# One Trainium2 kernel, two forms of the non-local map: from phi and g, or from the Gram matrix of the image

**Profile.** The page is one execution under the profiler, slowest core; times in us unless marked ns, Lnnn a source line. Parts: engine busy times, 40 slices in busy tenths (PEclk is TensorE's granted clock), DMA queues, the critical chain, the costliest instruction groups (busy, mean ns, idle before and its releaser), DMA issues. The chain is left out here.

```text
span 666.9 us, 19337 instructions
## 1 busy us (share of the span) xinstructions
PE 537.2 (81%) x8202; PEld 381.2 (57%) x8202; DVE 512.1 (77%) x1369; ACT 373.1 (56%) x564; POOL 158.3 (24%) x99
## 2 busy tenths in 40 slices
PE   0253657688999799989998898989997999889876
PEld 0143545366576567656766666666765676545543
DVE  5657758867878887888789788979788878867632
ACT  4415626652677567754885387637865433555242
POOL 0500500260205220431135021612052200221120
PEclk9976658797999999998999899999999999899889
DMA  6570290184018800790049303960185004211012
GB/s 262 91 227 1 41 276 3 65 132 186 2 37 182 258 3 1 203 301 6 3 160 217 132 2 105 176 229 2 23 228 132 2 2 159 74 54 64 31 65 95
DMA packets 80246, 70.63 MB, mean 106 GB/s; under 512 B 67616, under 2 KB 67616, under 8 KB 80032
## 3 DMA queue, kind: packets, MB, share of 16 engines
q1 hardware_dynamic: 80160, 69.39, 37.4%
HBM read 35.83 MB, written 16.78 MB: 79 GB/s over the span
## 5 line engine op out<-in xcount | busy, mean ns | idle before, releaser
L410 POOL TENSOR_TENSOR x_l<-x,x_h 128x1024 f16<-128x1024 f32 x32 | 68.9, 2155 | 87.6 <-ACT x_h L537 86.3
L428 POOL TENSOR_TENSOR x_l<-xs,x_h 128x1024 f16<-128x1024 f32 (+1 forms) x32 | 69.0, 2169 | 77.2 <-ACT x_h L524 77.2
L529 ACT ACTIVATE x<-x,gshift,gscale 128x1024 f32<-128x1024 f32 x32 | 39.6, 1238 | 53.8 <-DVE gshift L863 53.8
L997 DVE SCALAR_TENSOR_TENSOR pg_l<-ps,pg_h 128x512 f16<-128x512 f32 x64 | 43.7, 684 | 32.2 <-ACT pg_h L477 32.2
L477 ACT ACTIVATE pg_h<-ps 128x512 f16<-128x512 f32 x64 | 37.6, 597 | 50.1 <-PE ps L1232 50.1
L1226 PE MATMUL ps<-wpg_h,x_h 128*128 128x256 f16 x256 | 62.3, 282 | 0.0
L1226 PE MATMUL ps<-wpg_l,x_h 128*128 128x256 f16 x256 | 62.1, 281 | 0.0
L1226 PE MATMUL ps<-x_h,a_h 128*128 128x512 f16 x128 | 49.3, 385 | 6.0 <-DVE a_h L1020 5.9
L404 POOL TENSOR_TENSOR rstd<-gv,minus_half 128x2 f32<-128x2 f32 x16 | 11.1, 696 | 168.3 <-DVE gv L827 168.3
L1226 PE MATMUL ps<-mp_h,x_h 128*128 128x32 f16 x768 | 42.1, 179 | 10.5 <-ACT x_h L524 8.9
L1226 PEld LDWEIGHTS ps<-mp_h,x_h 128*128 128x128 f16 x768 | 40.5, 97 | 15.5 <-ACT x_h L524 9.0
(11 more groups left out here) (228 smaller groups left out, 1515.3 us busy)
## 6 DMA issues: line engine op xcount, KB each, us to landing
image<-x_dram SPq DMA_DIRECT2D x16, 1024.0 KB, 7.2
xres<-x_dram SPq DMA_DIRECT2D x16, 1024.0 KB, 8.1
out_dram<-pack SPq DMA_DIRECT2D x16, 512.0 KB, 6.5
out_dram<-ob SPq DMA_DIRECT2D x16, 512.0 KB, 5.2
pack<-pack_dram SPq DMA_DIRECT2D x1, 1280.0 KB, 11.7
pack<-pack_dram SPq DMA_DIRECT2D x1, 939.0 KB, 4.9
xt_h<-x_h SPq DMA_TRANSPOSE x16, 5.5
xt_l<-x_l SPq DMA_TRANSPOSE x16, 5.3
```

The source lines that it names most:

```text
L410: nc.gpsimd.tensor_tensor(x1l[:, i, ct, :], x1[:, i, ct, :], x1h[:, i, ct, :], ALU.subtract).then_inc(pool_gn2.sem, 1)
L428: nc.gpsimd.tensor_tensor(xl[:, k, 0:n], xs[:, k, 0:n], xh[:, k, 0:n], ALU.subtract).then_inc(pool_gn1.sem, 1)
L529: nc.scalar.activation(x1[:, i, ct, :], x1[:, i, ct, :], ACT.Identity, bias=gshift2[:, ct:ct + 1], scale=gscale2[:, ct:ct + 1]).then_inc(a ...
L997: nc.vector.scalar_tensor_tensor(pl[:, 2 * j:2 * j + 2, :].rearrange("p t c -> p (t c)"), ps[:, 4 + j % 2, :], S_PHI / (S_XN * S_W), ph[:, ...
```

**Starting point.**

| | before |
|---|---|
| time, median of 3 runs | 669.43 us (664.61 to 670.17) |
| the profiled execution's own time | 668.72 us |
| its span | 666.9 us |
| mean granted TensorE clock | 0.939 of full speed |
| PE busy | 537.2 us (81%) |
| PE weight load busy | 381.2 us (57%) |
| DVE busy | 512.1 us (77%) |
| ACT busy | 373.1 us (56%) |
| POOL busy | 158.3 us (24%) |
| DMA, share of 16 engines | 37.4% (main queue) |

**Computes.**

```python
def _L1_conv_ref(x, g_w, g_b, theta_w, theta_b, phi_w, phi_b, w_w, w_b, ...):
    g_x = conv1x1(g_w, g_b).transpose(0, 2, 1)
    theta_x = conv1x1(theta_w, theta_b).transpose(0, 2, 1)
    phi_x = conv1x1(phi_w, phi_b)
    f = jnp.einsum('bnc,bcm->bnm', theta_x, phi_x)
    y = jnp.einsum('bnm,bmc->bnc', f / N, g_x)
    w_y = jnp.einsum('oc,bcn->bon', w_w, y.transpose(0, 2, 1)) + w_b
    return batch_norm(w_y) + x

x = x + _L0_conv_ref(_gn(x), ...)
x = x + _L1_conv_ref(_gn(x), ...)
```

**Patch.** The product of phi and g over the positions is written as phi_w X X^T g_w^T, with the terms of the biases. `mat` then comes from the 256x256 Gram matrix X X^T of the normalised image and from its row sums. The image must have its positions on the partitions for that, so both float16 halves of it are transposed by DMA (`turn_x1`, two transposes for each image). `gram` forms high times high (`hh`, parts 0 and 1) and high times low (`hl`, parts 2 and 3); `half_map` multiplies them by the phi weights (and the cross term by the g weights as well), `whole_map` by the g weights, and `sum_rows` makes the bias terms from row sums that ACT accumulates while it normalises the image. Between these products ACT and DVE split the intermediate results into pairs. The orders of ACT, DVE and PE in a slot are adapted to it: `mat_parts` of image p comes later on DVE, and some of the last results use PSUM bank 3 in place of 2.

```diff
-        ph, pl = (sb(f"pg_{i}", [P, NT, C], F16) for i in "hl")
+        x1ht, x1lt = (sb(f"x1t_{i}", [P, CT, NT, P], F16) for i in "hl")
+        hhh, hhl, hlh, tyh = (sb(i, [P, CT, C], F16) for i in ("hh_h", "hh_l", "hl_h", "ty_h"))
+        tl = sb("t_l", [P, CT, P], F16)
+        s16 = sb("s16", [P, CT])
+        s3 = sb("s3", [P, CT, 2, 3], F16)
+        rmask, rx = (sb(i, [3, C], F16) for i in ("rmask", "rx"))
...
+        row_ps = ps[0:3, 7, P:P + C]
+        hh_ps, hl_ps, ty_ps = (ps[:, bank, :].rearrange("p (c o) -> p c o", c=CT) for bank in (4, 5, 2))
...
-        act_l1 = steps("act_l1", ["ph0", "ph1", "ph2", "ph3"])
+        act_l1 = steps("act_l1", ["hh", "hl", "rmask", "tyh"])
...
+            def turn_x1(l, i):
+                if exists(l - 1):
+                    sp.wait_ge(*pe_l1(l - 1, "hl"))
+                sp.wait_ge(*act_gn2(l, "x1h1"))
+                sp.dma_start_transpose(x1ht[:, :, :, :].rearrange("p c t m -> p (c t) m"),
+                                       x1h[:, i, :, :].rearrange("p c n -> p (c n)")).then_inc(x1h_turned, 16)
+                sp.wait_ge(*pool_gn2(l, "x1l1"))
+                sp.dma_start_transpose(x1lt[:, :, :, :].rearrange("p c t m -> p (c t) m"),
+                                       x1l[:, i, :, :].rearrange("p c n -> p (c n)")).then_inc(x1l_turned, 16)
...
+                if lp:
+                    turn_x1(t * PAIR - 3, 1)
...
+                if cv:
+                    turn_x1(t * PAIR - 2, 0)
...
-            def pg_hi(l, j):
...
+            def gram_hi(l):
+                act.wait_ge(*pe_l1(l, "hh"))
                 if exists(l - 1):
...
+                    act.wait_ge(*pe_l1(l - 1, "ty"))
+                nc.scalar.activation(hhh[:, :, :], hh_ps, ACT.Copy, scale=S_G / (S_XN * S_XN)).then_inc(act_l1.sem, 1)
+            def cross_hi(l):
+                act.wait_ge(*pe_l1(l, "hl"))
+                nc.scalar.activation(hlh[:, :, :], hl_ps, ACT.Copy, scale=S_G / (S_XN * S_XN)).then_inc(act_l1.sem, 1)
+            def row_mask(l):
+                act.wait_ge(*pe_l1(l, "row"))
+                nc.scalar.activation(rmask[:, :], row_ps, ACT.Copy, scale=second[:, :]).then_inc(act_l1.sem, 1)
+            def ty_hi(l):
+                act.wait_ge(*pe_l1(l, "ty"))
+                nc.scalar.activation(tyh[:, :, :], ty_ps, ACT.Copy, scale=S_PHI / (N * S_G * S_W)).then_inc(act_l1.sem, 1)
...
-                                     scale=gscale2[:, ct:ct + 1]).then_inc(act_gn2.sem, 1)
+                                     scale=gscale2[:, ct:ct + 1], accum_out=s16[:, ct:ct + 1]).then_inc(act_gn2.sem, 1)
...
-            def pg_lo(l, j):
...
+            def sum_parts(l):
+                dve.wait_ge(*act_gn2(l, "x1s1"))
+                s = s16[:, :].unsqueeze(2).to_broadcast([P, CT, 3])
+                nc.vector.tensor_scalar(s3[:, :, 0, :], s, 1.0 / S_XN, None, ALU.mult).then_inc(vec_l1.sem, 1)
+                dve.wait_ge(*vec_l1(l, "sh"))
+                nc.vector.scalar_tensor_tensor(s3[:, :, 1, :], s, 1.0 / S_XN, s3[:, :, 0, :],
+                                               ALU.mult, ALU.subtract).then_inc(vec_l1.sem, 1)
...
+            def gram_lo(l):
+                dve.wait_ge(*act_l1(l, "hh"))
+                nc.vector.scalar_tensor_tensor(hhl[:, :, :], hh_ps, S_G / (S_XN * S_XN), hhh[:, :, :],
+                                               ALU.mult, ALU.subtract).then_inc(vec_l1.sem, 1)
+            def row_parts(l):
+                dve.wait_ge(*act_l1(l, "rmask"))
+                nc.vector.scalar_tensor_tensor(rx[:, :], row_ps, S_PHI / (N * S_W), rmask[:, :],
+                                               ALU.mult, ALU.subtract).then_inc(vec_l1.sem, 1)
+            def t_lo(l):
+                dve.wait_ge(*act_l1(l, "tyh"))
+                nc.vector.scalar_tensor_tensor(tl[:, :, :], ty_ps[:, :, 0:P], S_PHI / (N * S_G * S_W), tyh[:, :, 0:P],
+                                               ALU.mult, ALU.subtract).then_inc(vec_l1.sem, 1)
...
-            def phi_g(l, i, j, free):
...
+            def gram(l, part, free):
+                if part == 0:
+                    pe.wait_ge(x1h_turned, (l + 1) * 16)
+                if part == 2:
+                    pe.wait_ge(x1l_turned, (l + 1) * 16)
                 if free:
                     pe.wait_ge(*free)
...
-            def g_phi(l, free):
...
+                out, right = (hh_ps, x1ht) if part < 2 else (hl_ps, x1lt)
+                for tile in range(part % 2 * NT // 2, part % 2 * NT // 2 + NT // 2):
+                    for ct in range(CT):
+                        last = nc.tensor.matmul(out[:, ct, :], x1ht[:, ct, tile, :], right[:, :, tile, :],
+                                                start=tile == ct == 0, stop=tile == NT - 1, skip_group_check=True)
+                if part % 2:
+                    last.then_inc(pe_l1.sem, 1)
+            def sum_rows(l, free):
+                pe.wait_ge(*vec_w(0, "btl"))
+                pe.wait_ge(*vec_l1(l, "sl"))
                 if free:
                     pe.wait_ge(*free)
...
+                terms = [((s3[:, ct, 0, :], s3[:, ct, 1, :]), (wpg[0][:, ct, :], wpg[1][:, ct, :])) for ct in range(CT)]
+                without_lo(LHS, row_ps, terms)
+                nc.tensor.matmul(row_ps, half_n[:, :], cb[:, :], start=False, stop=False, skip_group_check=True)
+                with_lo(LHS, row_ps, terms).then_inc(pe_l1.sem, 1)
+            def half_map(l, free):
+                if free:
+                    pe.wait_ge(*free)
+                pe.wait_ge(*act_l1(l, "hl"))
+                for out in range(CT):
+                    at = slice(out * P, (out + 1) * P)
+                    for ct in range(CT):
+                        nc.tensor.matmul(ty_ps[:, out, :], hlh[:, ct, at], wpg[0][:, ct, :], start=out == ct == 0, stop=False,
+                                         skip_group_check=True)
+                pe.wait_ge(*vec_l1(l, "hhl"))
+                for out in range(CT):
+                    at = slice(out * P, (out + 1) * P)
+                    terms = [((hhh[:, ct, at], hhl[:, ct, at]), (wpg[0][:, ct, 0:P], wpg[1][:, ct, 0:P])) for ct in range(CT)]
+                    without_lo(LHS, ty_ps[:, out, 0:P], terms, start=False)
+                    last = with_lo(LHS, ty_ps[:, out, 0:P], terms)
+                last.then_inc(pe_l1.sem, 1)
+            def whole_map(l):
+                terms = [((wpg[0][:, ct, P:C], wpg[1][:, ct, P:C]), (tyh[:, ct, 0:P], tl[:, ct, :])) for ct in range(CT)]
+                pe.wait_ge(*vec_l1(l, "rx"))
+                pe.wait_ge(*act_l1(l, "tyh"))
+                without_lo(RHS, mat_ps, terms)
+                for ct in range(CT):
+                    nc.tensor.matmul(mat_ps, tyh[:, ct, P:C], wpg[0][:, ct, 0:P], start=False, stop=False,
+                                     skip_group_check=True)
+                nc.tensor.matmul(mat_ps, rx[:, P:C], cb[:, 0:P], start=False, stop=False, skip_group_check=True)
+                nc.tensor.matmul(mat_ps, cb[:, P:C], rx[:, 0:P], start=False, stop=False, skip_group_check=True)
+                pe.wait_ge(*vec_l1(l, "tl"))
+                with_lo(RHS, mat_ps, terms).then_inc(pe_l1.sem, 1)
...
+                    gram(p, 0, vec_cv(a, "rl2") if cv else None)
                 if em:
                     gather(t, 1)
                 if lp:
...
+                    gram(p, 1, None)
                 if em:
                     apply_w1(t, 1)
                 if lp:
...
+                    gram(p, 2, vec_cv(a, "rl3") if cv else None)
                 if em:
                     square_norms(t, 1)
                 if gn:
...
                 if em:
                     next_bases(t, 1)
                 if lp:
...
+                    gram(p, 3, None)
+                    sum_rows(p, vec_gn1(g, "grp") if gn else vec_l1(p - 1, "biasa"))
                 if em:
                     round_logits(t, 2)
                 if cv:
-                    rebuild(b, 1, 0, vec_l1(p, "pl2") if lp else vec_cv(a, "rl2"))
+                    rebuild(b, 1, 0, vec_l1(p, "hhl") if lp else vec_cv(a, "rl2"))
                 if lp and cv and not em:
                     result(a - 2, 0, 3, act_out(a - 2, "out2"))
                 if cv:
-                    rebuild(b, 1, 1, vec_l1(p, "pl3") if lp else vec_cv(a, "rl3"))
+                    rebuild(b, 1, 1, act_l1(p, "hl") if lp else vec_cv(a, "rl3"))
                 if lp and cv and em:
                     result(a - 2, 0, 3, act_out(a - 2, "out2"))
                 if lp and not cv:
                     result(a - 2, 0, 2, act_out(a - 2, "out0"))
                 if lp:
-                    g_phi(p, vec_gn1(g, "grp") if gn else vec_l1(p - 1, "biasa"))
+                    half_map(p, vec_x1(a, "x1_2") if cv else None)
                 if lp and not cv:
-                    result(a - 2, 0, 3, act_out(a - 2, "out1"), 2)
+                    result(a - 2, 0, 3, act_out(a - 2, "out1"), 3)
                 if cv:
```

(93 more changed lines are left out.)

53 lines of the change are left out of this document (8 added, 45 removed).

**Estimate beforehand.** It took TensorE, busy for 81% of the span, to bound the kernel where the change acts. Its terms, -24 + 42 + 6 + 16 = +40 us, less about 30 us, led to 678 us, range 655 to 698 us.

**After the run.** Slower: a run takes 7.3% more time than it did.

The changed kernel is slower: 716.08 us median (715.65 to 718.91, four runs) against 669.08 us (four runs, the three of the table above and the profiled one); the ratio of the runs is 1.0725, with a 95% interval of 1.0669 to 1.0781. That is 47 us more, though the removed matmul columns were priced at 24 us.

The account below looks back on a forecast made before the run.

Parts of the forecast that it names:

- 30 us off: Whole kernel: about 30 us given back, as other engines run ahead, existing TensorE waits are swallowed and image a comes forward.
- 24 us less for columns: TensorE's phi, g and product against the Gram form: about 7.5 us per image becomes about 6.0 us, 24 us in all.
- 16 us more for the longer chain: Products and copies behind the Gram matrix: about 2 us more for image a, 16 us in all.
- Image a waits some 5 us more per slot: Before image a's first Gram matmul: a transpose landing 5.5 us after issue delays it some 5 us, 42 us over eight.
- Image p loses under 1 us: Between image p's copy and its Gram matmuls: the transpose costs under 1 us, some 6 us in all.
- image a comes earlier: In the slot's order: less VectorE work brings image a forward, one reason for the about 30 us taken off.

**Why the prediction was right about the direction and wrong about the size.**

The prediction said 678 us, with 655 to 698 us as its range; the measured time is 716.08 us. It named half of the main cause, the wait, and left out the other half, the clock behind it.

The main cause is that the Gram matmuls can't start before the DMA transposes of the normalised image have landed, and that TensorE stands for it and then works at half clock (in a slot in the middle of the execution it stands for 5.71 us, and the granted clock is 0.50 behind that). Two things had to be taken away to bring the time back. With matmuls that nobody reads put where TensorE stands, its granted clock in four such slots, the steady ones, was 1.00 in place of 0.93, and the changed kernel took 700.04 us: 16 us of the 47 are the clock, or some more, as the unread matmuls held up other work at the end. With the transposes not waited for either (the matmuls read the image as it lies) and TensorE kept busy, it took 669.8 us: the other 30 us are the waits. The parts depend on the order in which they are taken away; without the waits first, the time was 687.9 us, 28 us less, and the filling then gave 18 us. And the other way round, the transposes and the waits for them put into the kernel before, with nothing else changed, made it 40 us slower (707.97 us). The traffic of image a's transposes costs nothing that shows: with them left out, the time was 700.65 us, and with them but not waited for 700.4 us. Image p's were never left out, but with all of them issued and none waited for, the kernel so filled was as slow as the one before to 0.4%.

These runs split the prediction's sum in two. It put the waits for both images at 42 + 6 us and took 30 us off, 18 us net; alone they cost 40 us. It put the Gram form itself at 24 us less for columns and 16 us more for the longer chain, 8 us net less; with the same waits in both kernels, the Gram form was 8 us slower (716.08 against 707.97 us). So the steps that failed are the 30 us taken off, the clock put at nothing, and the 24 us for the columns counted in full.

Point by point:

- **TensorE bounds the kernel, so 24 us fewer matmul columns shorten it by 24 us: wrong.** The columns left, but not from the path. With the waits gone and the clock kept up, TensorE's busy time in four steady slots was 250.6 us without the 68 unread matmuls there (an estimate from their 0.215 us pitch), against 257.81 us before, and yet the slots took 286.4 us against 284.1 us. The 128 unread matmuls of the whole kernel (27.5 us by the same pitch) had found room in it. The kernel before was not filled, but its clock in these slots was 0.99, so it had little to gain. What holds image a's part is the time from its last high half to m, the result of the softmax rounds: the copy of m starts 6.0 us after the end of that half in the kernel before (361.11 and 367.15 us), and 6.0 us with the Gram form and no waits (441.09 and 447.05 us). Phi and g filled these 6 us, up to a wait of 0.64 us; the shorter Gram part stands there for 2.26 us. A share of 81% busy did not say that TensorE was the bound in this stretch.
- **Image a waits some 5 us more per slot, 42 us in all: nearly right as a wait.** TensorE stands for 5.71 us where it stood for 1.00 us, 4.7 us more. (By its row that 1.00 us ended not with the high half but with ScalarE's next step, 0.2 us later.) The transpose took 4.5 us to land in all but one of the slots, not 5.5 us.
- **Image p loses under 1 us, 6 us in all: too small.** Its transpose took 6.2 us to land in four slots, in which TensorE stands for 1.4 to 1.9 us; in the last one it stands for 5.76 us, as nothing is left to do meanwhile. Taking its wait away as well took the time from 700.4 to 687.9 us, 12 us.
- **The longer chain costs 2 us for image a: somewhat too large.** From the transposition of m to the next slot's first product it took 9.6 us before (438.87 to 448.46 us) and 10.7 us after (385.05 to 395.75 us), with about as much matmul in it: some 1 us, not 2.
- **About 30 us are given back, because the wait swallows others, the other engines run ahead and image a comes earlier: this step failed in its size, and image a's coming earlier is wrong.** With the transposes and their waits alone in the kernel before, TensorE waited 52.1 us for transposes and stood 31.2 us more in all (160.9 against 129.7 us): 21 us came back. In the changed kernel it waited 55.8 us and stood 41.4 us more: 14 us. There the wait for m was swallowed, but the largest old wait, for the softmax weights, stayed (21.2 us before, 20.6 us after), and image a came later, not earlier: its last high half ended 14.4 us after the third round's first product before (346.68 to 361.11 us), and 15.6 us after it now (359.05 to 374.62 us).
- **Not in the sum at all: the clock.** Every row that it used was at full clock. Behind 5.71 us without a matmul, 16 matmuls took 3.59 us that take 1.91 us at full clock. Even in the kernel before, with the transposes and waits put in, the same matmuls were busy for 544.7 us in place of 537.2 us, at a mean granted clock of 0.920 in place of 0.939.

That the direction was right is the wait's doing. That the sum ahead of the 30 us, 40 us more, lies near the measured 47 us is luck: it holds the 24 us that did not show, and nothing for the clock.

**What to carry to other kernels.**

Work saved on the busiest engine counts only in a stretch where that engine is what ends last: look at the stretch, follow what it would wait for next, and ask for how long that next wait is fixed. A transpose by DMA that is put between a producer and a consumer that met at once puts its whole latency between them: 4.5 us for image a, for which TensorE then stood 4.7 us longer in a steady slot. Image p had other work ahead of it; for it TensorE stood under 2 us in the steady slots, and 5.76 us in the last slot, where no work was left to hide the transpose. On TensorE such a wait is to be priced together with the half-clock stretch behind it; here even useless work in the wait took 12 us off.

**What the runs showed of the hardware.**

Added work made this kernel faster: 192 matmuls that nobody reads before image a's Gram part (24 for each of eight images) took 12 us off, from 716.08 to 703.79 us, and with no transpose waited for, 128 in stretches in which TensorE had little to do took 18 us off, from 687.92 to 669.8 us. The clock fell not only behind an empty stretch of 5.71 us. With no transpose waited for and nothing filled, it was at 0.50 from 458.5 to 464.5 us, behind a stretch from 454.0 to 458.5 us that was never empty: in three windows of 1.50 us TensorE was busy for 0.91, 0.89 and 0.50 us.

The same DMA transpose of 512 KB within the core's memory took 4.5 us from issue to landing for image a in seven of its eight slots, and 6.2 us for image p in four of its eight.
